# Adapter weights laid out transposed by the host, and Wo loaded one tile earlier with its split spread over the last tile

### What is the reference?

```python
h = s4d(x)                                   # [16, 128, 1024]
q, k, v = norm(h) @ Wq, norm(h) @ Wk, norm(h) @ Wv   # 32 heads, 8 key/value heads, rotated q and k
out = ctx.reshape(B, T, 1024) @ Wo           # attention, then Wo; added to h
# adapters, on the normalised result
logits = jnp.einsum('bsd,ed->bse', x, route_w)          # route_w [8, 1024]
topk_v, topk_idx = jax.lax.top_k(logits, 1)
route_weight = jax.nn.one_hot(topk_idx[..., 0], E) * topk_v
h = jnp.einsum('bsd,erd->bser', x, A)                   # A [8, 16, 1024]
wh = route_weight[..., None] * h
out = jnp.einsum('bser,eor->bso', wh, Bw)               # Bw [8, 1024, 16]
```

### What does the change do?

`kernel()` hands the routing weights over as [1024, 8], A as [1024, 128] and Bw as [128, 1024]. The core phase loads them straight into their final places during step 0, behind the first q, k and v loads: Bw as one transfer of 4 KB rows, the routing weights and A as transfers with 32-byte and 512-byte runs. PE's transposes and their 16 evictions are gone; instead ACT copies Bw's high part (one 128x1024 instruction, at group 2) and DVE takes the low part in place (one instruction, at group 3). The first routing product (step 2) now waits for these loads. The nine adapter transfers behind tile 14 are gone from the front phase. Wo's load is issued in tile 13 instead of tile 14, right behind the load of the last rows. DVE's eight low parts of Wo, which all stood between the rotations of blocks 1 and 2 of the last tile, are now two before block 0's rotation, three between blocks 0 and 1, and three between blocks 1 and 2.

```diff
@@ front_phase, SyncE
                     if i + 2 < NT:
                         load_rows(i + 2)
-                    if i + 2 == NT:
+                    if i + 3 == NT:
                         load_wo(sp)
-                        load_adapters(sp)
@@ front_phase, VectorE
                     if i + 1 < NT:
                         stats(i + 1)
+                    else:
+                        low_wo(0)
+                        low_wo(1)
                     rope(i, 0)
+                    if i + 1 == NT:
+                        for k in range(2, 5):
+                            low_wo(k)
...
                     else:
-                        for k in range(KC):
+                        for k in range(5, KC):
                             low_wo(k)
                 rope(NT - 1, 2)
@@ core_phase, SyncE
                 load_qk(0, 0)
...
-                sp.dma_start(route[:, :], d["L0_ffn_route_w"]).then_inc(d_a, 16)
                 load_qk(0, 1)
                 load_v(0, 0)
+                sp.dma_start(upraw[:, :], d["L0_ffn_Bw"]).then_inc(d_a, 16)
+                sp.dma_start(adapt[:, :, 0:E], d["L0_ffn_route_w"].rearrange("(k p) e -> p k e", p=P)).then_inc(d_ad, 16)
+                sp.dma_start(adapt[:, :, E:EA], d["L0_ffn_A"].rearrange("(k p) n -> p k n", p=P)).then_inc(d_ad, 16)
                 sp.wait_ge(s_tk, 1)
                 load_qk(1, 0)
@@ core_phase, VectorE
-                def low_up(s):
-                    for n in range(2 * s, 2 * s + 2):
-                        cols = slice((n % KC) * P, (n % KC + 1) * P)
-                        dve.wait_ge(s_sev, n + 1)
-                        V.tensor_tensor(uplo[:, cols], ps[:, B_O + n % 2, 0:P], up[:, cols].bitcast(F32), ALU.subtract).then_inc(s_upl, 1)
+                def low_up():
+                    dve.wait_ge(s_uph, 1)
+                    V.tensor_tensor(uplo[:, :], upraw[:, :], up[:, :].bitcast(F32), ALU.subtract).then_inc(s_upl, 1)
...
-                        if s == 0 and isinstance(i, int) and i == 1:
-                            low_up(NG - 1)
                         if z.core:
                             maxima(i, s)
-                        if z.first and s > 4:
-                            low_up(s - 1)
+                        if z.first and s == 3:
+                            low_up()
@@ core_phase, TensorE
-                def adapters(s):
-
-                    if s == 0:
-                        pe.wait_ge(d_a, 16 * (2 + KC))
-                    for n in range(2 * s, 2 * s + 2):
...
-                        if u == 0 and isinstance(i, int) and i == 1:
-                            pe.wait_ge(s_upl, KC)
...
                 def routes(i):
                     pe.wait_ge(s_tne, 2 * i - 2)
+                    if isinstance(i, int) and i == 2:
+                        pe.wait_ge(d_ad, 32)
+                        pe.wait_ge(s_upl, 1)
...
-                        if z.first:
-                            adapters(s)
@@ core_phase, ScalarE
-                def evict_adapters(s):
-                    for n in range(2 * s, 2 * s + 2):
...
+                def high_up():
+                    act.wait_ge(d_a, 16)
+                    A(up[:, :], upraw[:, :], ACT.Copy).then_inc(s_uph, 1)
...
-                        if z.first and s > 0:
-                            evict_adapters(s - 1)
-                        if s == 0 and isinstance(i, int) and i == 1:
-                            evict_adapters(NG - 1)
+                        if z.first and s == 2:
+                            high_up()
@@ build
-        def load_adapters(sp):
-
-            sp.dma_start(down[:, :], d["L0_ffn_A"].rearrange("e r n -> (e r) n")).then_inc(d_a, 16)
-            for k in range(KC):
-                sp.dma_start(upr[:, k, :, :], d["L0_ffn_Bw"][:, k * P:(k + 1) * P, :].rearrange("e o r -> o e r")).then_inc(d_a, 16)
@@ kernel
-        a = np.ascontiguousarray(a.T if name == "L1_ffn_W_base" else a)
+        if name in ("L1_ffn_W_base", "L0_ffn_route_w"):
+            a = a.T
+        if name == "L0_ffn_A":
+            a = a.reshape(E * R, L).T
+        if name == "L0_ffn_Bw":
+            a = a.transpose(0, 2, 1).reshape(E * R, L)
+        a = np.ascontiguousarray(a)
```

More of the change, by code:

```diff
@@ L45, in late_enough, with front_phase @@
     return not isinstance(i, int) or i * per + extra > 0
-def front_phase(nc, d, cst, s4d_out, qkv_out, wohi, woraw, wolo, load_wo, load_adapters, d_wo):
+def front_phase(nc, d, cst, s4d_out, qkv_out, wohi, woraw, wolo, load_wo, d_wo):
     ctx = ExitStack()
@@ L580, in _, with core_phase @@
                             high_wo(k)
-def core_phase(nc, d, cst, s4d_out, qkv_out, HO, down, uplo, upr, d_a, wohi, wolo):
+def core_phase(nc, d, cst, s4d_out, qkv_out, HO, upraw, uplo, wohi, wolo):
     ctx = ExitStack()
@@ L600, in core_phase @@
         adapt = sb("adapt", [P, KC, EA]); up = sb("up", [P, L], F32R)
-        route = sb("route", [E, L]); iota8 = sb("iota8", [P, E])
+        iota8 = sb("iota8", [P, E])
         mx = sb("mx", [P, 2, 4]); pr = sb("pr", [P, 2, 4, T]); pT = sb("pT", [P, 4, 4, T]); rsum = sb("rsum", [P, 2, 4])
@@ L609, in core_phase @@
         NA = 2 * KC
-        d_c = sem("d_c2"); d_h = sem("d_h2"); d_qk = [sem("d_qk0"), sem("d_qk1")]; d_v = [sem("d_v0"), sem("d_v1")]
-        s_zero = sem("s_zero"); s_str = sem("s_str"); s_sev = sem("s_sev")
+        d_c = sem("d_c2"); d_ad = sem("d_ad"); d_h = sem("d_h2"); d_qk = [sem("d_qk0"), sem("d_qk1")]; d_v = [sem("d_v0"), sem("d_v1")]
+        s_zero = sem("s_zero"); d_a = sem("d_a"); s_uph = sem("s_uph")
         s_tq = sem("s_tq"); s_tk = sem("s_tk"); s_qe = sem("s_qe"); s_ke = sem("s_ke"); s_ql = sem("s_ql"); s_kl = sem("s_kl")
@@ L1741, in build @@
                "eps": sb("eps", [P, 1]), "qturn": sb("qturn", [P, 1]), "rbig": sb("rbig", [P, 1]), "nhalf": sb("nhalf", [P, 1])}
-        d_a = ctx.enter_context(nc.semaphore("d_a"))
         d_wo = [ctx.enter_context(nc.semaphore(f"d_wo{j}")) for j in range(2)]
@@ L1754, in build @@
                 pass
-            down = later("down", [P, L]); upr = later("upr", [P, KC, E, R])
+            with nc.sbuf_tensor("upraw", [P, L], F32) as upraw:
+                pass
         def load_wo(sp):
@@ L1762, in load_wo @@
                     sp.dma_start(woraw[32 * jj:32 * jj + 32, 4 * jh:4 * jh + 4, :], src[jj, :, jh, :, :]).then_inc(d_wo[jh], 16)
-        def load_adapters(sp):
-            sp.dma_start(down[:, :], d["L0_ffn_A"].rearrange("e r n -> (e r) n")).then_inc(d_a, 16)
-            for k in range(KC):
-                sp.dma_start(upr[:, k, :, :], d["L0_ffn_Bw"][:, k * P:(k + 1) * P, :].rearrange("e o r -> o e r")).then_inc(d_a, 16)
-        front_phase(nc, d, cst, s4d_out, qkv_out, wohi, woraw, wolo, load_wo, load_adapters, d_wo)
+        front_phase(nc, d, cst, s4d_out, qkv_out, wohi, woraw, wolo, load_wo, d_wo)
         H = sb("H", [P, C * L])
-        core_phase(nc, d, cst, s4d_out, qkv_out, H, down, uplo, upr, d_a, wohi, wolo)
+        core_phase(nc, d, cst, s4d_out, qkv_out, H, upraw, uplo, wohi, wolo)
         stats, bound = sb("stats", [P, C, 2]), sb("bound", [P, 3, C])
```

### What does the profiler show before the change?

One profiled execution on the slowest core, in us unless ns is written; L12 is line 12 of the kernel. 1 busy time (PEld: TensorE's weight loads), 2 busy tenths in 40 slices (PEclk: granted clock), 3 DMA queues, 4 the chain that ended last, 5 costly groups with the idle time before them and its releaser, 6 DMA issues. The chain is left out here.

```text
span 1275.4 us, 19218 instructions
## 1 busy us (share of the span) xinstructions
PE 1095.6 (86%) x6299; PEld 877.2 (69%) x6299; DVE 810.8 (64%) x1739; ACT 563.0 (44%) x1789; POOL 408.7 (32%) x370
## 2 busy tenths in 40 slices
PE   2369999999992799999999999999477564999998
PEld 1258888888881577777777777777354452888887
DVE  5787686776634677777777777775535544545443
ACT  6464434444203777677776777765021211101100
POOL 0554454554421232323232333322021324222220
PEclk8579999999996999999999999999589776999999
DMA  7113323222266111111111111200250111010111
GB/s 255 33 42 107 107 76 106 93 87 104 93 146 136 44 52 43 41 41 42 51 43 41 41 41 51 59 23 19 20 178 17 49 34 34 33 49 33 49 49 50
DMA packets 76358, 83.37 MB, mean 65 GB/s; under 512 B 26336, under 2 KB 53472, under 8 KB 76304
## 3 DMA queue, kind: packets, MB, share of 16 engines
q1 hardware_dynamic: 76304, 82.70, 20.9%
HBM read 53.32 MB, written 29.36 MB: 65 GB/s over the span
## 5 line engine op out<-in xcount | busy, mean ns | idle before, releaser
L704 POOL TENSOR_TENSOR pr<-pr,rsum 128x512 f32<-128x512 f32 x128 | 133.2, 1040 | 312.4 <-DVE rsum L737 312.4
L1062 ACT ACTIVATE pr<-ps,mx 128x128 f32<-128x128 f32 x512 | 181.1, 377 | 12.0 <-DVE mx L732 12.0
L458 PE MATMUL ps<-whi,xhi 128*128 128x512 f32 x384 | 151.9, 396 | 0.6 <-DVE xlo L281 0.6
L460 PE MATMUL ps<-whi,xlo 128*128 128x512 f32 x384 | 150.5, 392 | 0.0
L459 PE MATMUL ps<-wlo,xhi 128*128 128x512 f32 x384 | 150.5, 392 | 0.0
L730 DVE TENSOR_TENSOR ps<-ps,mask 128x512 f32<-128x512 f32 x128 | 89.4, 698 | 86.9 <-PE ps L895 86.3
L1056 ACT ACTIVATE pT<-ps 128x512 f32<-128x512 f32 x128 | 77.1, 603 | 124.3 <-PE ps L902 123.7
L201 POOL TENSOR_TENSOR qkv<-qkv,rp 128x512 f32<-128x512 f32 (+1 forms) x48 | 65.8, 1370 | 160.1 <-DVE rp L304 159.3
L1062 ACT ACTIVATION_READ_ACCUMULATOR pr<-ps,mx 128x1 f32 x512 | 111.7, 218 | 0.0
L928 PE MATMUL ps<-wohi,ohi 128*128 128x512 f32 x256 | 101.5, 397 | 2.8 <-DVE uplo L756 1.6
L1659 PE MATMUL ps<-weffhi,xhi 128*128 128x512 f32 x256 | 102.4, 400 | 1.4 <-DVE xlo L1605 1.4
(11 more groups left out here) (257 smaller groups left out, 2374.3 us busy)
## 6 DMA issues: line engine op xcount, KB each, us to landing
qkv_out<-qkv SPq DMA_DIRECT2D x48, 256.0 KB, 2.0
s4d_out<-ST SPq DMA_DIRECT2D x16, 512.0 KB, 3.2
x<-s4d_out SPq DMA_DIRECT2D x16, 512.0 KB, 3.3
q<-qkv_out SPq DMA_DIRECT2D x32, 256.0 KB, 2.5
h<-s4d_out SPq DMA_DIRECT2D x16, 512.0 KB, 4.0
out<-o SPq DMA_DIRECT2D x16, 512.0 KB, 2.6
wraw<-in_L_attn_Wq SPq DMA_DIRECT2D x1, 4096.0 KB, 18.7
woraw<-in_L_attn_Wo SPq DMA_DIRECT2D x8, 512.0 KB, 11.9
```

The costliest lines, as they stand in the source:

```text
L458: M(out, xhi[:, k, :], whi[:, k, n], start=(k == 0), stop=False)
L460: last = M(out, xlo[:, k, :], whi[:, k, n], start=False, stop=(k == KC - 1))
L704: G.tensor_tensor(tile, tile, rsum[:, (s - 1) % 2, :].unsqueeze(2).to_broadcast([P, 4, T]), ALU.mult).then_inc(s_pn, 1)
L1062: last = A(pr[:, g % 2, j, :], ps[:, B_S + g % 2, j * T:(j + 1) * T], ACT.Exp, bias=mx[:, g % 2, j:j + 1], scale=-1.0, accum_out=rsum[:, g ...
```

### What were the times without the change?

| | |
|---|---|
| median of three runs | 1280.33 us (1279.23 to 1281.01) |
| profiled execution, its own time / span | 1277.23 us / 1275.4 us |
| mean granted TensorE clock | 0.931 |
| PE / DVE / ACT / POOL busy | 86% / 64% / 44% / 32% of the span |
| end of the last projection to the first transpose of the core phase | 386.16 to 408.00 us, no PE work, granted clock 0.59 |
| 408.0 to 415.3 us | PE busy 4.46 us, granted clock 0.50 |
| 415.3 to 446.0 us (step 0 and the start of step 1) | PE busy 23.84, ACT 24.78, DVE 19.59 us, granted clock 0.96 |
| 446 to 477 and 477 to 508 us (steady steps) | PE busy 30.20 and 29.91 us, granted clock 1.00 |
| issue of the Wo load (L1762) | 366.67 us, over 3.92 us |
| load of Wq alone, 4096 KB like Wo | 18.7 us from issue to landing |
| first ACT wait on Wo | 18.94 us, until 389.47 us |

### Faster or slower?

The edit saved 0.97% of the run time.

The changed kernel took 1266.95 us (median of five runs, 1265.01 to 1271.25) against 1280.33 us (over five runs 1277.99 to 1281.01). The ratio over all the runs is 0.9903, 95% interval 0.9882 to 0.9924, that is 12.4 us (9.7 to 15.1) faster; the two medians alone differ by 13.4 us. The two traces differ by less, 1275.4 to 1265.2 us, because the profiled execution of the kernel before was one of its quick ones (1277.23 us against the median of 1280.33).

| kernel | last projection ends | last rotation | first transpose | first Wo product | span |
|---|---|---|---|---|---|
| before | 386.16 | 399.65 | 408.00 | 438.93 | 1275.4 |
| changed | 386.35 | 391.91 | 400.01 | 429.28 | 1265.2 |

The account below looks back on a forecast made before the run. Wo's late landing was taken to bound the front phase's end, ACT much of step 0, PE the steps behind. Gains of 13.2 + 3.5 = 16.7 us gave 1263.6 us, range 1259.8 to 1267.5.

Parts of the forecast that it names:

- both terms of the sum: Whole kernel: 13.2 us won at the end of the front phase plus 3.5 us in step 0, 16.7 us.
- Wo lands at about 370 us, so the last rotation starts 13.2 us earlier: End of front phase: 4 MB load in 18.7 us as Wq's; last rotation at about 386.4 instead of 399.65.
- its case for slower: Front phase and step 0: stores queue behind Wo, DVE waits, PE stalls; short runs stall step 0; 1284 us, slower 0.02.
- A low part takes about 1.15 us, and two or three fit into each of DVE's waits: Last tile, DVE: about 1.15 us per low part of Wo, two or three in each wait for a projection.
- The low parts are hidden because they are spread: Last tile: low parts fit into DVE's waits for projections, so the last rotation starts at about 386.4 us.
- SyncE's 22.34 us of issuing for Bw would hold back the last stores: End of front phase: these 22.34 us disappear with the change; otherwise they would hold back the last stores.
- The short runs of the routing weights and A come just in time: Step 0: at 2.8 us per transfer, the next channel's q load is issued some 5 us later, just in time.
- Step 0 gains 3.5 us: Core phase: ACT's evictions fall 3.8 us, a 0.96 us copy comes in; with the first output product's wait, about 3.5 us.

### Why was the prediction wrong in size, point by point?

**Main cause.** The kernel became faster because Wo is loaded one tile earlier: with that part of the change alone (low parts spread as well) it took 0.9923 of the time before, about 9.9 of the 12.4 us, and with the adapter part alone 0.9988, about 1.5 us. In the traces the last rotation of the front phase moved from 13.49 to 5.56 us behind the last projection. The forecast was 1263.6 us with a range up to 1267.5; 12.4 us below 1280.33 is 1267.9, just outside it. The direction and the place were right; both terms of the sum were too large, and the first failed at the time at which Wo lands.

**Wo lands at about 370 us, so the last rotation starts 13.2 us earlier.** This is the step that failed; it was worth 7.93 us in the traces. The prediction gave the 4 MB of Wo the 18.7 us that the load of Wq had needed. Wo landed at 376.1 us, 24.4 us after its first issue. Wq's load was no measure for it: in its 18.7 us the DMA engines moved 6.98 MB, at a mean of 373 GB/s, while here they moved 5.56 MB at 221. At 221 GB/s, by an estimate, the 4.19 MB of Wo alone take 19.0 us; most of the other 5.4 are the 0.52 MB of rows ahead and the stores behind, which the forecast also left out. That Wq's 4.19 MB over 18.7 us give 224 GB/s, nearly the same rate, is chance. The better measure stood in the trace of the kernel before: there Wo itself took 22.80 us (366.67 to 389.47), at 214 GB/s, and 22.80 us after 351.66 is 374.5. Why Wo moves more slowly than Wq was not tested. Each of its eight transfers writes 32 partitions, and Wq's writes all 128.

The same busy queue brought a wait that the prediction had named only in its case for slower: DVE stood 5.07 us, until 376.52, for a store that took 19.5 us to land instead of 2.0. With half of Wo's bytes, and the same work on ACT and DVE, both waits went and the last rotation started 0.42 us after the last projection, 5.14 us closer to it. So the time that Wo's bytes take is what the forecast had too short. Which of the two waits costs more no run tells, and either would have held DVE nearly as long: Wo's high parts start at 376.10 and the store lets DVE go at 376.52. The Trainium skill, "DMA: Bandwidth & Descriptors", section "Two DMAs through the same engine are not ordered", says that within one queue of one engine descriptors start in order; by that rule the stores stand behind Wo, and the trace agrees, with 19.5 us against 2.0.

**A low part takes about 1.15 us, and two or three fit into each of DVE's waits.** The size was wrong, by 2.8 us in all. Alone, a low part takes 1.21 us (1.14 from start to start when they follow each other); where POOL adds the two halves of a rotation beside it, it takes up to 2.32. The changed kernel puts low parts beside three such additions. DVE and POOL there (timeline):

```profile
377.79 3.45 DVE L308 TENSOR_TENSOR wolo<-woraw,wohi 128x1024 fp32r<-128x1024 f32 x2
377.95 2.21 POOL L200 TENSOR_TENSOR qkv<-qkv,rp 128x512 f32<-128x512 f32 x1 [11.48 <-DVE rp L303]
...
382.22 4.03 DVE L308 TENSOR_TENSOR wolo<-woraw,wohi 128x1024 fp32r<-128x1024 f32 x3
382.38 1.66 POOL L200 TENSOR_TENSOR qkv<-qkv,rp 128x256 f32<-128x256 f32 x1 [2.22 <-DVE rp L303]
...
387.43 4.55 DVE L308 TENSOR_TENSOR wolo<-woraw,wohi 128x1024 fp32r<-128x1024 f32 x3
```

The view of the line has min/median/max of one, in ns:

```profile
L308 DVE TENSOR_TENSOR wolo<-woraw,wohi x8: 1210/1214/2321, 377.8 to 390.8; 128x1024 fp32r<-128x1024 f32 x8
```

The eight take 3.45 + 4.03 + 4.55 = 12.03 us, against 9.17 before, where no addition ran beside them; POOL's addition of 512 columns takes 2.21 us instead of 1.29. With the eight low parts together and one addition beside them they took 10.26 us, which fits: about 1 us for each addition. The times read as if each engine waited for the other's whole instruction: the first low part, 1.21 us from 377.79, ends at 379.00; POOL's addition, begun at 377.95, ends at 380.16; the second low part, 2.2 us long, ends at 381.24, about 1.1 us after it. The Trainium skill, "SBUF — State Buffer", section "SBUF: two separate sides", describes the port pair that VectorE and GpSimd share as an exclusive lock rather than a split of bandwidth, for DVE instructions with two inputs in SBUF against a GpSimd instruction that reads SBUF; the trace agrees, with 2.32 us against 1.21. This term alone did not decide: with half of Wo's bytes the low parts were as slow (3.45 + 2.89 + 1.21 + 4.58 = 12.13 us), and the last rotation was in time, since DVE started on them 4.7 us earlier (373.11 against 377.79). In the changed kernel it is part of the 5.56 us all the same, as DVE has no idle time between 376.52 and 391.91 us; the 5.14 us above and these 2.8 overlap and do not add up.

**The low parts are hidden because they are spread.** The prediction reckoned on that. With an early load and all eight together the last rotation came 6.05 us after the last projection, only 0.49 later than with the spreading. The spreading fills 2.2 us in which DVE would stand idle, and gives 1.8 of them back, because it puts the low parts beside three of POOL's additions instead of one. That kernel was 5 us slower in its trace nevertheless, and nine tenths of that lie elsewhere, with a cause that stays open (see the last section).

**SyncE's 22.34 us of issuing for Bw would hold back the last stores.** Wrong. With the Wo part alone, and all nine adapter transfers in their old place, the issuing shrank to 14.56 us and the last rotation stood at 391.91 us, as in the changed kernel. So most of the issuing time before had been a wait, as the rows read for room in the queue, and not a price per transfer of 2.8 us, as the prediction took it: in the kernel before, one of the eight issues alone took 16.66 us, and the median of them is 0.64. With the adapter part of the change alone, and so without these transfers, nothing was won at the end of the front phase.

**The short runs of the routing weights and A come just in time.** Right, with room to spare. The routing weights and A were issued in 0.43 and 0.63 us, the next q load took 2.83 us to issue behind them, and PE used it at 419.45 us without a wait for DMA.

**Step 0 gains 3.5 us.** Half of it came: 30.93 to 29.27 us, and 1.84 us with the adapter part alone. The forecast had added 2.8 us of ACT's work (3.8 of evictions less 0.96) and about 0.7 for the wait of the first Wo product for the last low part of the adapters. That wait alone was 1.63 us in the kernel before:

```profile
438.93 0.47 PE L928 MATMUL ps<-wohi,ohi 128*128 128x512 f32 x1 [1.63 <-DVE uplo L756]
```

The first Wo product of the changed kernel does not wait, so the gain of 1.66 us is about this wait, and of ACT's 2.8 us nothing is left in sum. The clock is one likely reason. The transposes that the change removes from PE had also kept it up. Without them the granted clock was at half speed again from 11.5 to 20.8 us after the first transpose (411.5 to 420.8 us), where the kernel before, at the same distance, ran at 1.00, and a PE matmul of 512 columns took 0.63 us instead of 0.39. Step 0 in all seven traces, with the mean granted clock from the first transpose to the first Wo product:

| kernel | transposes on PE | clock | step 0, us |
|---|---|---|---|
| before | 24 of the adapters | 0.85 | 30.93 |
| Wo part alone | 24 of the adapters | 0.82 | 30.94 |
| changed | none | 0.70 | 29.27 |
| adapter part alone | none | 0.65 | 29.09 |
| half of Wo's bytes | none | 0.66 | 29.63 |
| low parts together | none | 0.67 | 30.52 |
| changed, 24 unread ones added | 24 of the identity | 0.84 | 28.17 |

The clock follows the transposes in every trace. The length follows it less well. The four kernels without transposes have the same step 0 and clocks of 0.65 to 0.70, yet take 29.09 to 30.52 us, and the one with the lowest clock is the shortest of them. With the unread transposes step 0 is shorter than in any of the four, by 1.1 us against the changed kernel, while the whole time did not move (1266.96 against 1266.95 us). So the clock costs here something like 1 us of the missing 1.8, an estimate from one trace each. The rest was not tested; ACT's evictions were counted in full, though it already stood idle for 0.2 to 0.9 us ahead of some head groups before the change. The prediction had counted nothing for the clock and had looked for its fall only in the gap ahead of step 0. The Trainium skill, "TensorE: Matmul & The Clock Gate", section "What's actually happening", says it thus: "the default state is throttled, and activity releases the throttle." The traces agree, with 0.50 in that stretch against 1.00 with the transposes put back.

### What carries over to other kernels?

Price a moved load by its own time in the trace at hand, and not by another load of the same size: Wo took 22.8 us before the move and 24.4 after it, and Wq, at 373 GB/s against some 220, 18.7. Then count what else stands in the queue: the small stores behind the load inherit its length, so ask which engine waits for one of those. Work that is moved into another engine's idle time must be priced beside what runs there, here 2.32 us beside POOL for 1.21 alone. In a stretch where PE is not the limit, taking work off PE can lower its clock (0.85 to 0.70 here) and return less than the work was worth.

### What did the runs show of the hardware?

Traces differ far from where the kernels do. From the first Wo product to the end three of the kernels do the same work, yet took 835.92 us in the changed kernel and 838.35 and 838.61 us in the kernels with half of Wo's bytes and with the low parts together. At the issue of the next phase's first load (474.57, 475.09 and 475.70 us after the first Wo product) they differ by 0.5 and 1.1 us; 26 us later, at that phase's fifth load of its basis (500.71, 502.33 and 502.79), by 1.6 and 2.1. PE has little to do there. The same 30 us (475 to 505 us after the first Wo product) as windows, in the changed kernel and in the one with the low parts together:

```profile
904.28:934.28 30.00, 15.98 (x79) 12.12 (x80) 12.82 (x39) 5.27 (x9) 7.20 (x9) 0.69 0.70 175
```

```profile
906.59:936.59 30.00, 14.74 (x72) 10.66 (x73) 13.11 (x37) 4.57 (x8) 6.40 (x8) 0.65 0.69 168
```

The clock is at 0.65 instead of 0.69 and PE gets through 72 instructions instead of 79. That the clock is the reason was not tested, and one kernel speaks against it: with the Wo part alone the clock in these 30 us was 0.66 and the fifth load came at 502.02, yet from the first Wo product to the end it took 835.73 us. Nor is it shown that the moved work shifted anything there, as each number is of one execution, and executions of one kernel differ by as much: the changed kernel's five runs span 6.2 us, and the four with half of Wo's bytes 2.1, of which the trace has the slowest. It means that a difference of 2 to 3 us between two traces of this size can come from a stretch that neither kernel changed, and that the local rows of a change are a better measure of it than the whole time.
